# Gated cross-attention block: output product from high and low halves in seven of eight groups

### What does this kernel compute?

```python
def reference(x, ctx_1024, g_xattn, g_ffn, ...):
    h = layernorm(x)
    q, k, v = h @ wq + bq, ctx_1024 @ wk + bk, ctx_1024 @ wv + bv
    q, k, v = (u.reshape(B, L, 16, 16) for u in (q, k, v))
    s = einsum('bhid,bhjd->bhij', q, k) / sqrt(16)
    a = einsum('bhij,bhjd->bhid', softmax(s), v)
    x = x + tanh(g_xattn[0]) * (a.reshape(B, L, 256) @ wo + bo)
    scale = max(mean(abs(w)), 1e-5)
    tern = clip(round(w / scale), -1, 1)
    return x + tanh(g_ffn[0]) * einsum('bsi,oi->bso', layernorm(x), tern * scale)
```

### Which lines change?

Three changes concern storage: LN of x gets two places where it had four (some early tiles borrow the buffer of the probabilities), projected chunks get five places where they had six (the first two groups borrow a sixth), and the absolute FFN weights move to the probabilities' buffer. For tiles 0 to 27 (seven groups) the output product becomes six fp32r matmuls, three for each half of the contraction: high by high, high by low, low by high. ScalarE writes the high half of a tile's attention (`attention_hi`), GpSimd subtracts it from the full value to get the low half (`attention_lo`); both stand first in their engine's step. The halves of the weight are made once on GpSimd (`wo_parts`). The last group keeps its float32 product.

```diff
--- before.py
+++ after.py
@@ -74,10 +74,14 @@
 
         x_all = sb("x_all", [P, SLOTS, D])
         c_in = sb("c_in", [P, 4, D])
-        xn = sb("xn", [P, 4, D])
+        xn = sb("xn", [P, 2, D])
+
+        attn_p = sb("attn_p", [P, 2, KC, L], F32R)
         xc_t = sb("xc_t", [P, 2, 2, 2 * KC, N], F32R)
         x1_t = sb("x1_t", [P, 2, 2, KC * L], F32R)
-        nat = sb("nat", [P, 6, N])
+        nat = sb("nat", [P, 5, N])
+
+        wo_h = sb("wo_h", [P, KC * D], F32R)
         q_z = sb("q_z", [P, 2, 2, HEADS, R])
         k_z = sb("k_z", [P, 2, GROUP, HEADS, R])
         v_z = sb("v_z", [P, 2, GROUP, HV, R])
@@ -109,7 +113,8 @@
         wv_t = sb("wv_t", [P, 2, KC, D], F32R)
         wo_t = sb("wo_t", [P, KC * D])
         wf_t = sb("wf_t", [P, KC * D], F32R)
-        wt = sb("wt", [P, KC * D])
+
+        wt = sb("wt", [P, KC * D], F32R)
         bo_gated = sb("bo_gated", [P, D])
         bias_col = sb("bias_col", [P, 3 * KC])
         gates = sb("gates", [P, 2])
@@ -189,6 +194,10 @@
         recip_done = sem("recip_done")
         attn_kept = sem("attn_kept")
         attn_turned = sem("attn_turned")
+        wo_hi = sem("wo_hi")
+        wo_lo = sem("wo_lo")
+        attn_hi = sem("attn_hi")
+        attn_lo = sem("attn_lo")
         out_done = sem("out_done")
         x1_ready = sem("x1_ready")
         x1_turned = sem("x1_turned")
@@ -207,8 +216,10 @@
         w_bank = [p_out, p_ffn, p_value, p_out, p_ffn]
         bo_row = attn
 
-        y_part = xn[:, 0:2, :]
+        y_part = xn[:, :, :]
         mean_row = attn_in[:, 1, 0, 0:P]
+        wf_abs = probs_t[:, 1, :, :, :].rearrange("p x h i -> p (x h i)")
+        wo_p = (wo_h, wt)
         ones_f = shifted[:, 0, 0:P]
         q_scale = float(HD) ** -0.5
 
@@ -258,6 +269,24 @@
 
         def x1t_bank(o):
             return p_tx[:, 256:512] if o < FREE else p_proj[0][:, 0:256]
+
+
+        def xn_at(t):
+            if t < OPENED and t % 4 >= 2:
+                return probs_t[:, 0, 8 * (t % 4 - 2):8 * (t % 4 - 2) + 8, :, :].rearrange("p x h i -> p (x h i)")
+            return xn[:, t % 2, :]
+
+        def nat_slot(g, c):
+            return c if g < 2 else (6 * g + c) % 5
+
+        def nat_at(g, c):
+            return attn_in[:, 1, 1, :] if nat_slot(g, c) == 5 else nat[:, nat_slot(g, c), :]
+
+
+        def nat_before(g, c):
+            if g < 2:
+                return g - 1, c
+            return max((p for p in ((i // 6, i % 6) for i in range(6 * g + c)) if nat_slot(*p) == nat_slot(g, c)))
 
 
         def wait_y(engine, f):
@@ -507,10 +536,12 @@
             def normal1(t):
                 i = t % 8
                 pool.wait_ge(x_loaded[t % 8], 16 * (t // 8 + 1))
-                if t >= 4:
+                if t >= OPENED + 2:
+                    pool.wait_ge(xc_turned, turns(t - 2))
+                elif t >= 4:
                     pool.wait_ge(xc_turned, turns(t - 4))
                 pool.wait_ge(base1_done, t + 1)
-                nc.gpsimd.tensor_scalar(xn[:, t % 4, :], x_all[:, t % SLOTS, :], rstd1[:, i:i + 1], base1[:, i:i + 1],
+                nc.gpsimd.tensor_scalar(xn_at(t), x_all[:, t % SLOTS, :], rstd1[:, i:i + 1], base1[:, i:i + 1],
                                         ALU.mult, ALU.add).then_inc(xn_ready, 1)
 
 
@@ -535,6 +566,20 @@
                 nc.gpsimd.tensor_tensor(x_all[:, f % SLOTS, :], x_all[:, f % SLOTS, :], y_part[:, i % 2, :], ALU.add
                                         ).then_inc(y_added, 1)
 
+            def wo_parts():
+                pool.wait_ge(w_hi, 4)
+                nc.gpsimd.tensor_copy(wo_h[:, :], wo_t[:, :]).then_inc(wo_hi, 1)
+                pool.wait_ge(wo_hi, 1)
+                pool.wait_ge(wf_ready, 1)
+                nc.gpsimd.tensor_tensor(wt[:, :], wo_t[:, :], wo_h[:, :].bitcast(F32), ALU.subtract
+                                        ).then_inc(wo_lo, 1)
+
+            def attention_lo(o):
+                g, q = o // GROUP, o % GROUP
+                pool.wait_ge(attn_hi, o + 1)
+                nc.gpsimd.tensor_tensor(attn_p[:, 1, :, :], attn_in[:, g % 2, :, q * P:q * P + P],
+                                        attn_p[:, 0, :, :].bitcast(F32), ALU.subtract).then_inc(attn_lo, 1)
+
             def add_bias(o):
                 if o == 0:
                     pool.wait_ge(bo_ready, 1)
@@ -543,6 +588,9 @@
                                         ).then_inc(bias_added, 1)
 
             def step(s):
+                o = at(s, "out")
+                if o is not None and o < NT - GROUP:
+                    attention_lo(o)
                 t = at(s, "ln1")
                 if t is not None:
                     spreads1(t, 1)
@@ -558,6 +606,8 @@
                     gains2(o)
                 if FIRST <= s < FIRST + 2:
                     fill_v(1, s - FIRST)
+                if s == FIRST + 6:
+                    wo_parts()
 
             fill_k(0, 0)
             fill_k(0, 1)
@@ -602,7 +652,7 @@
                 act.wait_ge(w_transposed, 4)
                 act.activation(wo_t[:, :], w_bank[3][:, :], ACT.Copy).then_inc(w_hi, 1)
                 act.wait_ge(w_loaded[4], 16)
-                act.activation(wt[:, :],
+                act.activation(wf_abs,
                                w_raw[4].rearrange("p c d -> p (c d)"), ACT.Abs,
                                accum_out=scal[:, 0:1]).then_inc(abs_summed, 1)
 
@@ -615,7 +665,7 @@
             def write_chunk(g, c):
                 act.wait_ge(nat_ready, place(g, c) + 1)
                 act.dma_start(chunk_rows((k_dram, v_dram, q_dram)[c // KC], g, c % KC),
-                              nat[:, c, :].rearrange("p (k r) -> p k r", r=R)).then_inc(nat_written[c // KC], 16)
+                              nat_at(g, c).rearrange("p (k r) -> p k r", r=R)).then_inc(nat_written[c // KC], 16)
 
             def keep_chunk(g, c):
                 i = place(g, c)
@@ -626,8 +676,9 @@
                     else:
                         act.wait_ge(q_bias_scaled, 1)
                 if g > 0:
-                    act.wait_ge(nat_written[c // KC], 32 * g)
-                src, to = p_proj[i % 2][:, :], nat[:, c, :]
+                    was = nat_before(g, c)
+                    act.wait_ge(nat_written[was[1] // KC], 32 * (was[0] + 1))
+                src, to = p_proj[i % 2][:, :], nat_at(g, c)
                 if g < NG - 1:
                     y = 16 if KINDS[c // KC][3] else 8
                 else:
@@ -663,7 +714,19 @@
                 act.activation(y_part[:, i % 2, :], p_ffn[:, 0:D], ACT.Copy, scale=gain2[:, f % 8:f % 8 + 1]
                                ).then_inc(y_scaled, 1)
 
+            def attention_hi(o):
+                g, q = o // GROUP, o % GROUP
+                if q == 0:
+                    act.wait_ge(attn_loaded[g % 2], 16 * KC * (g // 2 + 1))
+                if o >= 1:
+                    act.wait_ge(out_done, o)
+                act.activation(attn_p[:, 0, :, :], attn_in[:, g % 2, :, q * P:q * P + P], ACT.Copy
+                               ).then_inc(attn_hi, 1)
+
             def step(s):
+                o = at(s, "out")
+                if o is not None and o < NT - GROUP:
+                    attention_hi(o)
                 f = at(s - 1, "ffn")
                 if f in SHARED:
                     scale_y(f)
@@ -789,7 +852,7 @@
                 else:
                     dve.wait_ge(wt_meant, 1)
                     dve.tensor_tensor(wf_t[:, :].rearrange("p (c d) -> p c d", c=KC),
-                                      wt[:, :].rearrange("p (c d) -> p c d", c=KC),
+                                      wt[:, :].bitcast(F32).rearrange("p (c d) -> p c d", c=KC),
                                       p_ffn[:, 0:D].rearrange("p (a d) -> p a d", a=1).to_broadcast([P, KC, D]),
                                       ALU.subtract).then_inc(wf_ready, 1)
 
@@ -1036,7 +1099,7 @@
                 for u in range(t, t + 2):
                     if what == "x":
                         pe.wait_ge(xn_ready, u + 1)
-                        src = xn[:, u % 4, :]
+                        src = xn_at(u)
                     else:
                         pe.wait_ge(c_loaded[u % 4], 16 * (u // 4 + 1))
                         src = c_in[:, u % 4, :]
@@ -1056,7 +1119,7 @@
                 else:
                     pe.wait_ge(xc_lo, {8: 6, 9: 7, OPENED: 10}.get(t, t))
                 for i in range(2 * KC):
-                    src = xn[:, t % 4, i * P:i * P + P] if i < KC else c_in[:, t % 4, (i - KC) * P:(i - KC) * P + P]
+                    src = xn_at(t)[:, i * P:i * P + P] if i < KC else c_in[:, t % 4, (i - KC) * P:(i - KC) * P + P]
                     last = pe.transpose(tr_bank(t)[:, i * L:(i + 1) * L], src, ident[:, :])
                 last.then_inc(xc_turned, 1)
 
@@ -1065,7 +1128,7 @@
                 pe.wait_ge(mean_ready, 1)
                 pe.wait_ge(wt_ready, 1)
                 for kc in range(KC):
```

(21 more changed lines are left out.)

### Where does the old version spend its time?

One profiled execution on the slowest core, in us unless ns is written; L12 is line 12 of the kernel. 1 busy time (PEld: TensorE's weight loads), 2 busy tenths in 40 slices (PEclk: granted clock), 3 DMA queues, 4 the chain that ended last, 5 costly groups with the idle time before them and its releaser, 6 DMA issues.

```text
span 233.1 us, 7649 instructions
## 1 busy us (share of the span) xinstructions
PE 221.9 (95%) x2896; PEld 187.2 (80%) x2896; DVE 167.3 (72%) x437; ACT 95.9 (41%) x194; POOL 122.1 (52%) x264
## 2 busy tenths in 40 slices
PE   8899977999999999999999999999999999999993
PEld 8777855878788888888888888888888888897772
DVE  3668493469566966886868866775566788888883
ACT  3364451445443435444354444444323453433230
POOL 8784686634622672555455533622213455646762
PEclk9999997999999999999999999999999999999998
DMA  6799999996989879778996799369966593356352
GB/s 219 231 250 287 318 262 258 230 284 164 225 246 299 225 210 275 192 198 245 243 264 181 194 284 218 89 161 236 259 156 158 170 245 90 115 143 132 70 136 90
DMA packets 95732, 48.09 MB, mean 206 GB/s; under 512 B 77520, under 2 KB 91728, under 8 KB 95696
## 3 DMA queue, kind: packets, MB, share of 16 engines
q1 hardware_dynamic: 45200, 34.49, 53.1%
q10 hardware_dynamic: 50496, 13.11, 25.0%
HBM read 26.61 MB, written 20.97 MB: 204 GB/s over the span
## 4 chain that ended last, share of the span: by engine, by line
PE 83%; DMA 9%; DVE 3%; ACT 2%; issue 1%; ACTq 1%; SPq 0%; DVEq 0%
PE p_proj L1025 26%; PE p_score L962 14%; PE p_value L996 12%; PE p_out L1115 11%; PE p_ffn L1133 6%; PE p_tr L1060 4%; DMA attn_in<-scratch_attn 3%; PE p_tx L977 3%; PE p_tx L1095 3%; DMA scratch_q<-nat 2%; DMA q_z<-scratch_q 2%; DMA scratch_attn<-attn_t 2%; PE p_proj L1095 2%; PE p_proj L1008 1%; ACTq L617 1%
## 5 line engine op out<-in xcount | busy, mean ns | idle before, releaser
L689 ACT ACTIVATE probs_t<-p_tx,half_bias 128x256 f32<-128x256 f32 x64 | 26.9, 474 | 40.8 <-PE p_tx L977 40.8
L962 PE MATMUL p_score<-k_z,q_z 128*32 128x64 f32 x1024 | 37.2, 298 | 3.4 <-DMA q_z<-scratch_q 3.4
L637 ACT ACTIVATE nat<-p_proj,bias_col 128x512 f32<-128x512 f32 x48 | 33.6, 701 | 12.4 <-ACT nat L637 6.1
L996 PE MATMUL p_value<-v_z,probs_t 128*32 128x68 f32 x1024 | 36.5, 295 | 0.0
L962 PEld LDWEIGHTS p_score<-k_z,q_z 128*32 128x32 f32 x1024 | 28.8, 144 | 9.1 <-DMA q_z<-scratch_q 3.6
L520 POOL TENSOR_SCALAR var<-mv 128x1 f32<-128x1 f32 x32 | 7.1, 222 | 53.5 <-DVE mv L900 53.5
L1115 PE MATMUL p_out<-wo_t,attn_in 128*128 128x256 f32 x128 | 33.4, 384 | 0.1
L996 PEld LDWEIGHTS p_value<-v_z,probs_t 128*32 128x32 f32 x1024 | 30.4, 126 | 0.6
L851 DVE TENSOR_REDUCE row_max<-p_score 128x16 f32<-128x256 f32 x32 | 13.5, 422 | 21.5 <-PE p_score L962 20.8
L1025 PE MATMUL p_proj<-xc_t,wk_t 128*128 128x512 f32 x96 | 27.1, 422 | 1.8 <-DVE xc_t L814 1.8
L1025 PE MATMUL p_proj<-xc_t,wq_t 128*128 128x512 f32 x96 | 26.9, 417 | 0.0
(11 more groups left out here) (129 smaller groups left out, 364.4 us busy)
## 6 DMA issues: line engine op xcount, KB each, us to landing
scratch_k<-nat ACTq DMA_DIRECT2D x16, 256.0 KB, 5.0
scratch_v<-nat ACTq DMA_DIRECT2D x16, 256.0 KB, 4.2
k_z<-scratch_k SPq DMA_DIRECT2D x64, 64.0 KB, 2.7
scratch_q<-nat ACTq DMA_DIRECT2D x16, 256.0 KB, 3.5
v_z<-scratch_v SPq DMA_DIRECT2D x32, 128.0 KB, 3.4
q_z<-scratch_q SPq DMA_DIRECT2D x16, 256.0 KB, 4.5
out_x<-x_all SPq DMA_DIRECT2D x32, 128.0 KB, 2.1
c_in<-in_ctx SPq DMA_DIRECT2D x30, 128.0 KB, 3.6
```

What stands on the lines that cost most here:

```text
L637: act.activation(to, src, ACT.Identity, bias=bias_col[:, c:c + 1]).then_inc(nat_ready, 1)
L689: act.activation(probs_t[:, e % 2, :, half, :], p_turn.rearrange("p (k i) -> p k i", i=HEADS), ACT.Exp, bias=half_bias[:, half:half + 1]). ...
L962: last = pe.matmul(cols[32 * sq:32 * sq + 32, s2, sl, :, :], q_z[:, g % 2, :, :, :].rearrange("p a i r -> p (a i) r")[:, :, r], k_z[:, g % ...
L996: last = pe.matmul(cells[32 * sq:32 * sq + 32, s2, a, :, :], probs_t[:, v % 2, 8 * s2 + 2 * sq + a, :, :].rearrange("p x i -> p (x i)"), v ...
```

### How fast was the old version?

| | |
|---|---|
| Time, median of 3 | 235.09 us (234.25 to 235.22) |
| Profiled execution, its own time | 234.79 us |
| Its span in the profile | 233.1 us, 7649 instructions, granted clock 0.989 |
| TensorE matmul busy | 221.9 us (95%) |
| TensorE weight load busy | 187.2 us (80%) |
| VectorE / ScalarE / GpSimd busy | 167.3 us (72%) / 95.9 us (41%) / 122.1 us (52%) |
| Share of the chain that ended last | TensorE 83%, DMA 9%, VectorE 3%, ScalarE 2% |
| Output product, 128 matmul records | 33.4 us busy |

### Faster or slower?

Change in run time: +5.4%.

The changed kernel takes 247.36 us (median of 4, 246.42 to 248.50) beside 235.14 us before: a ratio of 1.0537, 95% interval 1.0499 to 1.0575. It is 12.2 us slower, twice the loss that was forecast and above the range. The profiled execution is the longest of the four, 248.50 us with a span of 246.8 us.

What follows compares the result with a forecast made beforehand. TensorE, busy 95% of the span, was taken to set the pace, with a new loop through GpSimd binding once projections end. Sum: 235.1 - 2 + 1.8 + 6.3 = 241.2 us, range 237.5 to 244.5.

Steps and rivals of the forecast that it cites:

- The GpSimd loop: Subtraction queued behind the previous tile's gain: products at least 4.3 us apart, losing 1.8 us (tiles 17-24) and 6.3 (24-27).
- The projection stretch: First 17 steps, while projections run: steps of 5.8 to 7.2 us hide the loop, saving about 2 us.
- The tail: Last four tiles: follow unchanged but later, with no term of their own in the sum.
- The shorter product: Output product on TensorE, 28 tiles: about 0.71 us instead of 0.87, saving 0.16 a tile, 4.5 in all.
- the case in which the low halves are always ready in time: Loop never binds at TensorE's products: all 28 savings hold, 230.6 us; any faster result was given 0.08.
- The storage: Fewer places for LN and chunks: should cost nothing, since their readers finish a step earlier.

### Why was the prediction wrong in size: two queues, not one?

**The main cause.** The change made every output product wait for a copy on ScalarE and a subtraction on GpSimd, and put both at places in their in-order queues where they come too late. With both moved forward and not an instruction less, the kernel took 235.98 us instead of 247.36; the kernel before took 234.93 on that chip. So 11.4 of the 12.2 us lost come from the order on the two engines. Moved alone, the subtraction gave back 5.9 us and the copy 5.1.

**The GpSimd loop: right, in mechanism and size.** The prediction said that the subtraction for a tile stands behind the gain of the tile before, which needs that tile's product, so that products can't be closer than 4.3 us. The trace after has them 4.20 to 4.23 us apart up to tile 27, wherever projections don't stretch the step. In one turn of the chain of waits after, the gain ends 3.50 us after the product starts, the subtraction takes 0.69 us and the step to the next product 0.04, where the prediction put 3.45, 0.73 and 0.1, the last from no row. From product 17 to 24 the loop cost 1.2 us (forecast 1.8), from 24 to 27 it cost 6.1 us (forecast 6.3). With the subtraction alone moved ahead of the gain, the kernel took 241.45 us and the three intervals fell from 12.66 to 8.33 us.

**The projection stretch: this step failed.** The prediction held the loop to be hidden while projections run and booked a saving of about 2 us there. Seventeen intervals took 108.77 us instead of 106.88: a loss of 1.9, so this term was off by 3.9 us. It was seen that ScalarE's copy could come late, but the wait was taken as a discount on the saving and not added up as a chain: the exponentials (0.84 us), the copies of two projected chunks (kept chunks, 0.69 and 0.74 us) with a DMA issue and a wait behind each, the copy of the high half (0.42 us), the subtraction (0.73 us), and then the product, 4.37 us after the exponentials in a step with two chunks. The prediction also took the shortest step before as 5.8 us, where the trace has four of 5.4 to 5.6. The loss sits in the seven steps that TensorE had finished in 5.4 to 5.6 us (one chunk) or 6.7 to 6.8 (two chunks): they became 5.8 and 7.0, 2.3 us more in all. The ten that had taken 5.8 or 7.2 together became 0.4 us shorter. With the copy alone moved ahead of the kept chunks, the stretch took 104.22 us and the kernel 242.27.

**The tail: taken as only shifted, and it grew.** The prediction let the last four tiles follow unchanged but later. From product 27 to the end they took 18.23 us instead of 15.77, or 2.5 more. Of these, 1.7 lie between products 27 and 31 (8.85 instead of 7.13). TensorE had been busy for only 6.16 us of the 12.5 ahead, with waits of 1.3, 2.2 and 2.8 us before products 25, 26 and 27, and from 226.5 to 233.4 us it was granted half of full clock, 1.2 GHz, where before it had kept full clock, 2.4 GHz, until after its last matmul. The first float32 product in this stretch shows a merged length of 1.91 us where its later kin have 1.10. With the subtraction moved, the four intervals took 6.99 us at full clock; with only the copy moved, the same waits stayed, the clock fell too (219.4 to 226.3 us) and the intervals took 8.81 us.

Idle time ahead isn't all that decides: the kernel with the subtraction moved and the one with both moves have the same waits before products 26 and 27 (0.8 and 1.1 us), and in the profile with both the clock was at half for 3.4 us and the intervals took 8.33. The Trainium skill, in "TensorE: Matmul & The Clock Gate", section "Part 1: The HAM clock gate (the "warmup" mystery)", lists two states of TensorE's clock, 1.2 and 2.4 GHz, set by how busy the engine has lately been; the traces agree so far, as the clock fell during the waits here and again after a wait of 3.2 us in the kernel with the subtraction alone moved (0.66 over the next 5 us). The other 0.7 us come after product 31: the end of the span lies 2.9 us behind VectorE's last instruction instead of 2.2, and the runs don't show why.

**The shorter product: right, but only once nothing waits.** The prediction gave a saving of 0.16 us a tile. Where TensorE sets the pace, with both moves, 17 tiles saved 2.67 us, which is 0.157 each. The 230.6 us that it gave for the case in which the low halves are always ready in time were not reached: with both moves TensorE still waited for them at products 20, 26 and 27 (2.3, 0.8 and 1.1 us), and the kernel took 235.98. The Trainium skill's page "FP8 and Floating Point Precision", section "TensorE Precision Notes", counts four passes through the array for true float32. As an estimate from that page's count, two matmuls of 256 columns make eight passes and six reduced ones, taken at one pass each, make six, at 2.4 GHz 0.85 against 0.64 us; the trace has 0.87 and 0.70.

**The storage: right.** Fewer places for LN of x and for the chunks were held to be free, and alone they took 234.25 us against 234.93, within the error.

**What stays open.** In its profiled execution the changed kernel came to its first product 2.0 us later than before, 77.60 instead of 75.60 us. The clock differs there. TensorE waited 4.4 us for the first queries from DRAM and was granted half of full clock from 35.4 to 42.2 us; before, it waited 3.4 us and half clock ended at 40.3. With both moves, which change nothing up to there, it waited 3.9 us, half clock ended at 42.5 and the product came at 77.36. With the subtraction or the copy alone moved, it waited 2.1 and 2.5 us, half clock ended at 39.6 and 38.5, and the product came at 75.59 and 74.82. So these 2.0 us go with that wait and the clock behind it, and no run shows that the change made the wait longer.

Nor did both moves bring a gain. In the one profiled execution, which took 238.81 us, the saved 2.67 us go again at tile 20, where attention returns from DRAM and copy and subtraction follow one after the other (product 17 to 24 takes 1.7 us more than before), and at tiles 25 to 27 (1.8 us more). The trace with the subtraction alone moved has both losses too (2.6 and 1.8 us), so they don't hang on that execution. Before, TensorE waited only 0.3 us for that transfer; why it comes later beside the products is not shown. At tiles 26 and 27 the chain, with the subtraction moved, runs through GpSimd from 217.5 to 223.4 us without a pause of more than 0.1 us: there the added subtraction, 0.69 us a tile, stands in the chain itself. Whether the copy and the subtraction could be taken out of these waits was not tried.

### What carries over to other kernels?

When a helper engine gets a new step on the way to the bottleneck, write down for each such engine all that stands ahead of it in its queue, add the durations up from the instruction that frees it to the one that waits, and compare the sum with each kind of step, the shortest first; the engine's busy share (GpSimd 58%, ScalarE 44% after the change) says nothing about it. If the new step's input is ready early, issue it ahead of whatever in that queue needs the bottleneck's newest result: here two moved calls were worth 11.4 us. A wait that opens on TensorE can cost more than its length, as the granted clock may fall behind it: price it both ways.

### What did the hardware show unexpectedly?

At tiles 25 to 27 the loop of 4.22 us left TensorE waiting 1.3 to 2.8 us a turn. The granted clock fell to half during the last of these waits, and the last four intervals took 8.85 us instead of 7.13, with the same float32 products for the last four tiles. In the two kernels with the subtraction moved, the waits before products 26 and 27 were alike, and the clock fell in one profile and not in the other.

A DMA issue on ScalarE's queue holds back the next instruction there: between two kept chunks, with one issue between them (0.37 us in its record), ScalarE stood 0.50 us, and 0.44 us again between the second chunk and the copy.
